# A linear-attention and ternary feed-forward block: the key bias written into the M bank by ScalarE instead of added by a matmul, and one feed_2 tile moved

### What does this kernel compute?

```python
def ref_block(x, ...):                       # x: 8 x 1024 x 256
    q = elu(x @ Wq.T + bq) + 1; k = elu(x @ Wk.T + bk) + 1; v = x @ Wv.T + bv     # 16 heads of 16
    KV = einsum('bhsd,bhsm->bhmd', k, v)
    Z  = 1.0 / (einsum('bhsd,bhd->bhs', q, k.sum(axis=2)) + 1e-06)
    attn = einsum('bhsd,bhmd,bhs->bshm', q, KV, Z) @ Wo.T + bo
    x = layernorm(x + attn)
    h = layer_norm(x, ln1_g, ln1_b) @ ternary(w1).T + b1                         # 256 -> 1024
    h = layer_norm(gelu(h), ln2_g, ln2_b)
    return layernorm(x + h @ ternary(w2).T + b2)                                 # 1024 -> 256
```

### Which lines change?

From half 2 on the matmul that adds the key bias (`ones_r` by `bk_parts`) is left out. Instead ScalarE copies a tile `seed` of 128x512 (the bias of the keys plus 1 in every row, and zeros for the values) into the M bank, and the six matmuls of the key tile accumulate onto it: the first has start=False. TensorE waits for the new semaphore m_seeded, ScalarE, ahead of a write, for the bank's last drain. In TensorE's order feed_2's last tile of half n-2 now comes directly behind project_q, and key tile 0 between attend 1 and attend 2, so VectorE makes k_sb of tile 0 behind the second pair of attention rows. ScalarE writes seed 0 ahead of the first query chunk, seed 1 ahead of key tile 0's copies, seed 2 ahead of key tile 1's and seed 3 ahead of key tile 2's. The seed is loaded by one more DMA, and two more instructions of VectorE in half 0 finish it. bk_last and ce_rows lie in y2 now. Halves 0 and 1 keep the matmul.

```diff
@@ -163,13 +163,12 @@
         c1_parts = sb("c1_parts", [P, EC, 2], F32R)
         b1_lo = sb("b1_lo", [P, HC])
         bk_parts = sb("bk_parts", [P, E], F32R)
-        bk_last = sb("bk_last", [2, E])
+        seed = sb("seed", [P, 2 * E])
         row_sign = sb("row_sign", [2, 1])
         bv_all = sb("bv_all", [P, E])
         bo_all = sb("bo_all", [P, E])
         b2_all = sb("b2_all", [P, E])
         b1_all = sb("b1_all", [P, HC])
-        ce_rows = sb("ce_rows", [2, E])
         pick = sb("pick", [2, 2, P])
         c_all = sb("c_all", [P, E])
         e_all = sb("e_all", [P, E])
@@ -239,6 +238,8 @@
         wkv_raw = attn[:].rearrange("p t e -> p (t e)").rearrange("p (c e) -> p c e", c=EC)
         wo_raw = y2[:, 0, 0:EC, :]
         bk_row = y2[0:2, 1, NT - 1, :]
+        bk_last = y2[0:2, 1, 1, :]
+        ce_rows = y2[0:2, 1, 0, :]
         w1_raw = g[:, 0:4, :].rearrange("p a s -> p (a s)")
         w2_raw = g[:, 4:8, :].rearrange("p a s -> p (a s)")
 
@@ -270,6 +271,9 @@
         exp_q_made = sem("exp_q_made")
         q_made = sem("q_made")
         exp_k_made = sem("exp_k_made")
+        bk_all_loaded = sem("bk_all_loaded")
+        seed_made = sem("seed_made")
+        m_seeded = sem("m_seeded")
         state_summed = sem("state_summed")
         state_step = sem("state_step")
         kv_made = sem("kv_made")
@@ -327,6 +331,7 @@
             sp.dma_start(wo_raw, wo).then_inc(w_loaded[2], 16)
             load_x(Half(0))
             load_x(Half(1))
+            sp.dma_start(seed[:, 0:E], bk.rearrange("(a e) -> a e", a=1).to_broadcast([P, E])).then_inc(bk_all_loaded, 16)
             sp.wait_ge(xt_made, 2)
             load_xt(Half(3))
 
@@ -574,6 +579,18 @@
                 if first:
                     pe.wait_ge(prep, PREP_BK)
                 pe.matmul(M[bank][:, 0:E], ones_r[:], bk_parts[:], start=False, stop=True).then_inc(m_filled, 1)
+
+            def project_seeded_kv(h, t, mu):
+
+                _, bank = mu.take()
+                pe.wait_ge(m_seeded, h.ahead(-4).at(NT, t + 1))
+                k = 0
+                for xt, w in ((xt_hi, wkv_hi), (xt_lo, wkv_hi), (xt_hi, wkv_lo)):
+                    for ec in range(EC):
+                        mm = pe.matmul(M[bank][:], xt[:, ec, t * P:t * P + P], w[:, ec], start=False,
+                                       stop=(k == 3 * EC - 1), skip_group_check=True)
+                        k += 1
+                mm.then_inc(m_filled, 1)
 
             def sum_state(h, kv_drained, tiles=range(NT)):
 
@@ -735,7 +752,7 @@
                 pe.wait_ge(t_drained, u)
                 pe.wait_ge(prep, PREP_PICK)
                 for i in range(2):
-                    mm = pe.matmul(T[bank][:, i * E:i * E + E], pick[:, i], ce_rows[:], start=True, stop=True)
+                    mm = pe.matmul(T[bank][:, i * E:i * E + E], pick[:, i], ce_rows, start=True, stop=True)
                 mm.then_inc(t_filled, 1)
 
             def half(h):
@@ -744,18 +761,23 @@
                 if near:
                     pe.wait_ge(xt_made, h.at(1, 3))
                     project_q(h.ahead(2), 0, fu)
+                if h.n >= 2:
+                    feed_2(h.ahead(-2), NT - 1, mu)
+                else:
                     project_kv(0, mu)
                 attend(h, 0, tu)
                 attend(h, 1, tu)
                 if h.n == 0:
                     project_kv(1, mu)
-                if h.n >= 2:
-                    feed_2(h.ahead(-2), NT - 1, mu)
+                elif near and h.n >= 2:
+                    project_seeded_kv(h.ahead(2), 0, mu)
                 attend(h, 2, tu)
                 attend(h, 3, tu)
                 attn_drained = tu.first + tu.k
-                if near and h.n >= 1:
+                if h.n == 1:
                     project_kv(1, mu)
+                elif near and h.n >= 2:
+                    project_seeded_kv(h.ahead(2), 1, mu)
                 if near:
                     first_keys_drained = mu.first + mu.k
                 if h.n == 0:
@@ -777,7 +799,10 @@
                         turn_gelu(h.ahead(-1), 1, t, tu)
                 if near:
                     for t in range(2, NT):
-                        project_kv(t, mu)
+                        if h.n < 2:
+                            project_kv(t, mu)
+                        else:
+                            project_seeded_kv(h.ahead(2), t, mu)
                     kv_drained = mu.first + mu.k
                 if h.n == 0:
                     rows_u, rows_bank = tu.ahead(EC)
@@ -904,6 +929,12 @@
                 act.wait_ge(relu_k_made, h.at(NT, t + 1))
                 act.activation(exp_k[:, t % 2], exp_k[:, t % 2], ACT.Exp, scale=-1.0).then_inc(exp_k_made, 1)
 
+            def seed_keys(h, t):
+
+                u, bank = m_uses(h).ahead(1 + t)
+                act.wait_ge(m_drained, u - 1)
+                act.activation(M[bank][:], seed[:], ACT.Identity).then_inc(m_seeded, 1)
+
             def make_gelu(h, j, fu):
                 u, bank = fu.take()
                 act.wait_ge(f_filled, u + 1)
@@ -960,16 +991,23 @@
                 for t in range(NT + (h.n == 0)):
                     tu.take()
                 if near:
+                    if h.n >= 2:
+                        seed_keys(h, 0)
                     exps_q(h.ahead(2), 0, fu)
+                    if h.n >= 2:
+                        mu.take()
+                        seed_keys(h, 1)
                     keys_values(h.ahead(2), 0, mu)
-                if h.n >= 2:
-                    mu.take()
                 hi_parts(a_hi_made, at_hi, tu)
                 for t in range(OT + NT * late):
                     tu.take()
                 if near:
+                    if h.n >= 2:
+                        seed_keys(h, 2)
                     keys_values(h.ahead(2), 1, mu)
                     exps_q(h.ahead(2), 1, fu)
+                    if h.n >= 2:
+                        seed_keys(h, 3)
                     keys_values(h.ahead(2), 2, mu)
                     keys_values(h.ahead(2), 3, mu)
                 hi_parts(h_hi_made, ht_hi, tu, scale="g1")
@@ -985,6 +1023,8 @@
                     if j >= 1:
                         make_g_hi(h, j - 1)
                 make_g_hi(h, HC - 1)
+                if h.n == 1:
+                    act.wait_ge(seed_made, 2)
                 if h.n < NH - 3:
                     act.activation(table[:, 1:2], ones[:, 0:1], ACT.Exp)
 
@@ -1234,10 +1274,10 @@
 
             dve.wait_ge(setup_made, SETUP)
             done(dve.tensor_copy(bk_parts[0:2, :], bk_row))
-            done(dve.tensor_scalar(bk_last[:], bk_row, ident[0:2, 1:2], None, ALU.mult))
+            done(dve.tensor_scalar(bk_last, bk_row, ident[0:2, 1:2], None, ALU.mult))
             done(dve.tensor_tensor(row_sign[:], ident[0:2, 0:1], ident[0:2, 1:2], ALU.subtract))
             settled()
-            done(dve.scalar_tensor_tensor(bk_parts[0:2, :], f32(bk_parts[0:2, :]), row_sign[:], bk_last[:], ALU.mult,
+            done(dve.scalar_tensor_tensor(bk_parts[0:2, :], f32(bk_parts[0:2, :]), row_sign[:], bk_last, ALU.mult,
                                           ALU.add))
             assert steps[0] == PREP_BK
             dve.wait_ge(xt_loaded[1], 16)
@@ -1337,7 +1377,7 @@
             def make_ce_rows(tu):
                 u, bank = tu.take()
                 dve.wait_ge(t_filled, u + 1)
-                dve.tensor_copy(ce_rows[:], T[bank][0:2, 0:E]).then_inc(t_drained, 1)
+                dve.tensor_copy(ce_rows, T[bank][0:2, 0:E]).then_inc(t_drained, 1)
 
             def make_ce(tu):
                 u, bank = tu.take()
@@ -1352,12 +1392,14 @@
                 tu, mu, fu = t_uses(h), m_uses(h), f_uses(h)
                 near, late = h.n < NH - 2, h.n >= 1
                 make_attn(h, tu, 0)
-                if near:
+                if h.n < 2:
                     make_k(h.ahead(2), 0, mu)
-                if h.n >= 2:
+                else:
                     make_y2(h.ahead(-2), NT - 1, mu)
                 make_attn(h, tu, 2)
                 if near:
+                    if h.n >= 2:
+                        make_k(h.ahead(2), 0, mu)
                     make_q(h.ahead(2), 0, fu)
                 if h.n == 0:
                     make_b1(tu)
@@ -1393,6 +1435,9 @@
                     make_kv(h.ahead(2))
                 if h.n == 0:
                     x_lo(h.ahead(3), xt_hi, xt_lo)
+                    dve.wait_ge(bk_all_loaded, 16)
+                    dve.tensor_scalar(seed[:, 0:E], seed[:, 0:E], 1.0, None, ALU.add).then_inc(seed_made, 1)
+                    dve.memset(seed[:, E:2 * E], 0.0).then_inc(seed_made, 1)
                 for j in range(HC):
                     if late and j == 0:
                         make_y2(h.ahead(-1), 0, mu)
```

### What does the profiler show before the change?

One profiled execution on the slowest core, in us unless ns is written; L12 is line 12 of the kernel. 1 busy time (PEld: TensorE's weight loads), 2 busy tenths in 40 slices (PEclk: granted clock), 3 DMA queues, 4 the chain that ended last, 5 costly groups with the idle time before them and its releaser, 6 DMA issues.

```text
span 605.5 us, 12215 instructions
## 1 busy us (share of the span) xinstructions
PE 591.7 (98%) x3898; PEld 527.6 (87%) x3898; DVE 520.8 (86%) x1340; ACT 385.5 (64%) x660; POOL 401.4 (66%) x569
## 2 busy tenths in 40 slices
PE   9999999999999999999999999999999999999995
PEld 7886898989989898998989999898998989897785
DVE  4887889878988889878998789987898888888997
ACT  6747758574776847577684775757477584714661
POOL 1478249195783948669395775939578394898483
PEclk9999999999999999999999999999999999999999
DMA  8402010002002030100203011030200102000002
GB/s 317 141 23 69 2 36 36 35 2 88 18 11 93 0 104 0 69 35 0 104 0 104 0 56 48 0 104 0 94 10 16 56 1 71 0 36 2 35 1 106
DMA packets 8673, 29.09 MB, mean 48 GB/s; under 512 B 1090, under 2 KB 1732, under 8 KB 8388
## 3 DMA queue, kind: packets, MB, share of 16 engines
q1 hardware_dynamic: 8352, 28.45, 13.3%
q10 hardware_dynamic: 292, 0.28, 0.1%
HBM read 20.33 MB, written 8.39 MB: 47 GB/s over the span
## 4 chain that ended last, share of the span: by engine, by line
PE 83%; DVE 7%; POOL 4%; ACT 3%; issue 2%; DMA 1%; SPq 0%; POOLq 0%; DVEq 0%
PE F L637 17%; PE M L658 17%; PE M L572 12%; PE T L534 11%; PE T L613 7%; PE F L558 6%; PE state L587 4%; PE T L601 4%; PE T L545 2%; POOL g L402 1%; POOL g L399 1%; DVE g_lo L1195 1%; PE M L576 1%; DVE st L1114 1%; DMA attn<-in_wkv 1%
## 5 line engine op out<-in xcount | busy, mean ns | idle before, releaser
L912 ACT ACTIVATE g<-F,b_all,step 128x512 f32<-128x512 f32 x128 | 99.6, 778 | 51.4 <-PE F L637 51.0
L1195 DVE SCALAR_TENSOR_TENSOR g_lo<-g,vec,g_hi 128x512 fp32r<-128x512 f32 x128 | 113.5, 889 | 19.6 <-ACT g_hi L917 18.9
L658 PE MATMUL M<-w_t,g_hi 128*128 128x256 f32 x496 | 124.8, 289 | 1.2 <-DVE g_lo L1195 0.6
L658 PE MATMUL M<-w_t,g_lo 128*128 128x256 f32 x496 | 121.5, 281 | 0.0
L637 PE MATMUL F<-at_hi,w_t 128*128 128x512 f32 x240 | 100.2, 418 | 0.5 <-ACT g L912 0.5
L658 PEld LDWEIGHTS M<-w_t,g_hi 128*128 128x128 f32 x496 | 93.2, 188 | 3.4 <-DVE g_lo L1195 1.0
L637 PE MATMUL F<-at_lo,w_t 128*128 128x512 f32 x240 | 95.0, 396 | 0.0
L658 PEld LDWEIGHTS M<-w_t,g_lo 128*128 128x128 f32 x496 | 93.6, 189 | 1.2
L917 ACT ACTIVATE g_hi<-g,vec 128x512 fp32r<-128x512 f32 x128 | 89.8, 714 | 0.0
L1114 DVE BATCH_NORM_STATS2 st<-T 128x6 f32<-128x512 f32 x128 | 87.0, 686 | 1.1 <-PE T L534 1.1
L453 POOL TENSOR_TENSOR r<-var,minus_half 128x4 f32<-128x4 f32 x16 | 16.8, 1047 | 103.9 <-DVE var L1148 103.9
(11 more groups left out here) (192 smaller groups left out, 1476.9 us busy)
## 6 DMA issues: line engine op xcount, KB each, us to landing
x_bo<-in_x SPq DMA_DIRECT2D x16, 512.0 KB, 3.3
xt_raw<-in_x_turned SPq DMA_DIRECT2D x15, 512.0 KB, 3.7
out<-y SPq DMA_DIRECT2D x15, 512.0 KB, 2.9
g<-in_w SPq DMA_DIRECT2D x2, 1024.0 KB, 9.2
xt_raw<-in_x_turned SPq DMA_DIRECT2D x2, 256.0 KB, 3.7
attn<-in_wkv SPq DMA_DIRECT2D x1, 512.0 KB, 5.3
y<-in_wq ACTq DMA_DIRECT2D x1, 256.0 KB, 3.7
y<-in_wo SPq DMA_DIRECT2D x1, 256.0 KB, 10.8
```

Of the source, the lines that this page charges most:

```text
L658: mm = pe.matmul(rows[:, 0:E], part[:, h.par, j, t * P:t * P + P], w2_t[:, j], start=(j == 0 and part is g_hi), stop=(j == HC - 1 and part ...
L912: act.activation(g[:, j], F[bank][:], ACT.Gelu, scale=step[:, 0:1], bias=b1_all[:, j:j + 1]).then_inc(gelu_made, 1)
L1195: dve.scalar_tensor_tensor(g_lo[:, h.par, j], g[:, j], vcol("g2", j), f32(g_hi[:, h.par, j]), ALU.mult, ALU.subtract).then_inc(g_lo_made, 1)
```

### What were the times without the change?

| | |
|---|---|
| time, median of 3 | 607.3 us (607.04 to 607.37) |
| the profiled execution: its time, its span | 607.25 us, 605.5 us |
| TensorE busy (matmul) | 591.7 us, 98% |
| VectorE busy | 520.8 us, 86% |
| ScalarE busy | 385.5 us, 64% |
| GpSimd busy | 401.4 us, 66% |
| mean granted TensorE clock | 0.999 |

### What did the forecast say?

The prediction took TensorE alone to bound the kernel where the change acts. Removed matmuls save 5.6 us and new waits cost 0.9 us: 607.3 - 5.6 + 0.9 = 602.6 us, range 601.3 to 604.8.

### What happened to the run time?

The edit hardly moved the run time (-0.16%).

| | before | after |
|---|---|---|
| time, median of 20 runs each | 607.25 us (606.73 to 607.76) | 606.30 us (605.56 to 606.86) |
| ratio after/before | | 0.9984, 95% interval 0.9977 to 0.9991 |
| span of the profiled execution | 605.5 us | 604.7 us |
| TensorE matmuls, busy | 3898, 591.7 us | 3850, 589.9 us |
| ScalarE busy | 385.5 us | 411.1 us |

The kernel became 0.95 us (0.16%) faster, where 4.7 us were forecast, and the time lies above the forecast range, which ended at 604.8 us. The 48 matmuls are gone, and ScalarE has the 48 writes of `seed`.

A forecast was written before the change was run, and what follows sets the result against it.

The forecast's parts named there:

- TensorE alone to set the pace: Between 200 and 500 us TensorE alone bounds the kernel, so a matmul taken from it shortens the time unless a new wait appears.
- The bias matmul: Key tiles of halves 2 to 13: shown with 279 ns, 0.12 us in the chain; 48 x 0.117 = 5.6 us saved.
- ScalarE had room: ScalarE's 48 added writes, about 0.6 to 0.7 us each, mostly fit into idle time ahead of at_hi and key tile 2.
- Seed 2: Third bias write of a half: delays the next k_sb by 0.6 us, nearly all swallowed by VectorE's idle 0.55 us before y1.
- the price of the new waits: Allowances in twelve halves: 12 x 0.15 = 1.8 us, half of it counted as likely, 0.9 us.
- Seed 1: Bias write behind feed_2's drain and y2 row: ends at 284.9 us, just when TensorE wants it; 0.1 us per half allowed.
- a draw: The bias write ahead of key tile 1 was forecast to end at 284.9 us, just when TensorE wants it.
- turn_z's second bank: TensorE reaches the transposes of z 0.24 us earlier, the bank drained only some 0.4 us ahead; another 0.05 us allowed.
- The length of a half: Each half of the loop was taken as about 28.6 us, with 0.47 us of bias matmuls removed from it.

### Why the forecast of 602.6 us was wrong

**The cause of what was measured.** The change takes 48 matmuls of 0.117 us, 5.6 us, out of TensorE's stream, and the kernel gets 0.95 us faster (607.25 to 606.30 us, ratio 0.9984, 0.9977 to 0.9991). Most of the rest comes back as short waits of TensorE. Though busy 299.96 of 300 us between 200 and 500 us, it had little time in hand: in the kernel before, VectorE's attention rows were ready only 0.12 us, and the bank for the second chunk of turn_z (the transposes of z) only 0.16 us, ahead of the weight loads that need them, and 0.23 us, two bias matmuls, went out of the stretch ahead of each. The third wait is new: key tile 1 asks for seed 1, the copy that ScalarE may write into the M bank only when VectorE has made the y2 row out of it. That the removal itself is good and that VectorE's drains take most of it back is shown by a pair of runs. With less work in VectorE's attention rows and in one of its bn_stats (the lighter VectorE, below), the changed kernel took 603.27 us, 3.86 us less than before; the kernel before, with the same work left out, took 607.13 us, exactly as without. So 0.95 us turned into 3.86 by relieving an engine whose relief was worth nothing before the change. The last 1.7 us of the 5.6 did not come back by it.

**What held.** The forecast took TensorE alone to set the pace before the change, and it did: the lighter VectorE brought nothing there. The bias matmul costs 0.12 us in the chain of waits and not the 0.28 us of its row. ScalarE had room: the four writes take 0.58 to 0.61 us each, and with feed_2's y2 row moved ahead of the attention rows, so that seed 1 came in time, a steady half lasted 35.703 us, as long as with neither seeds nor bias matmul in the same order. Seed 2 was swallowed by VectorE's idle 0.55 us ahead of y1. The new order alone made no difference that can be measured: with the bias matmul kept in it 607.38 us against 607.03.

**The step that failed: the price of the new waits, put at 0.9 us in the sum; the trace shows 4.6 us.** The forecast allowed 0.1 us a half for seed 1 and 0.05 us for turn_z and counted half of it; it put the delay by seed 2 at nearly nothing and named no other wait. Between the half's start and project_o TensorE needed 131.43 us in halves 2 to 13 before and 131.58 us after, though 2.81 us of matmuls were gone. From project_o through turn_z 0.96 of 2.81 us came back. The feed-forward part behind it lost 0.36 us and the last stretch, behind half 13, 0.28 us. Term by term:

- *Seed 1, 0.1 us a half allowed and only half of it counted.* It took 0.19 us in a steady half (those from half 3 on) and 0.71 us in half 2, 2.7 us in all. The forecast put the seed's end at 284.9 us and TensorE's asking for it at the same time. The seed's end was read off the rows of the engines, TensorE's asking off the chain of waits, and the two do not agree: in the trace of the kernel before, the chain has key tile 1 start at 285.02 us and its row at 284.77. That is 0.25 us, more than the margin; taken off the rows, with the 0.12 us of one bias matmul gone, TensorE would have been seen to ask at 284.65, well ahead of the seed. The attend pair and the first matmuls of key tile 1, before and then after (there the half starts 0.13 us later on the trace's clock):

```profile
283.93 1.09 PE L601 MATMUL T<-kv,q_t 128*128 128x136 f32 x8
284.77 0.72 PE L572 MATMUL M<-wkv_hi,xt_hi 128*128 128x512 f32 x2
```

```profile
283.95 1.09 PE L618 MATMUL T<-kv,q_t 128*128 128x136 f32 x8
284.97 0.72 PE L590 MATMUL M<-wkv_hi,xt_hi 128*128 128x512 f32 x2
```

  In the changed kernel TensorE would have started key tile 1 at about 284.79 us, 0.84 us behind the attend pair as before; the seed ended at 284.91, counted from the half's start some 0.1 us earlier than forecast, and key tile 1 started at 284.97. And a wait that the forecast itself saw as a draw was counted at half.
- *Half 2 was taken for a steady half.* VectorE comes out of half 1 later: its last g_lo ends 5.0 us behind the first row of half 2 and 4.4 us behind that of a steady half, so y2 and with it seed 1 are 0.5 us later. Half 2 became 0.33 us longer, 36.26 after 35.93 us.
- *The attention rows ahead of their transposes: not in the sum, and no reason given.* The forecast followed the new instructions, not the old waits that the removed matmul had covered. With the bias matmul left out and nothing else changed, the kernel took 604.78 us against 607.03, 2.25 us of 5.6, and the eight transposes took 0.99 instead of 0.87 us in the chain, their weight loads waiting 0.33 us for VectorE's attention rows. In the changed kernel this wait is hidden behind the one for seed 1. With the y2 row ahead of the attention rows the seed came in time in a steady half, the time fell by about 0.9 us to 605.16 us, and the transposes took 1.00 us instead.
- *turn_z's second bank: 0.05 us allowed, 0.10 us measured,* 1.17 us in all. The forecast had the bank free some 0.4 us ahead of TensorE. By the rows of the kernel before, the bn_stats that frees it ends at 297.55 us and the weight loads of the second chunk begin at 297.71 (the fifth of the eight, 0.44 us behind the first), so it was 0.16 us, less than the 0.24 us by which the forecast had TensorE come earlier:

```profile
296.86 0.69 DVE L1114 BATCH_NORM_STATS2 st<-T 128x6 f32<-128x512 f32 x1
297.27 0.91 PEld L545 LDWEIGHTS T<-ident,z 128*128 128x128 f32 x8
```

  The wait stayed within 0.03 us of that in each kernel without the bias matmul, seeds or not, and fell only to 1.00 us with the lighter VectorE. The chain that frees the bank goes from project_o through y1, the power that GpSimd computes (1.02 us), z and a bn_stats; with the lighter VectorE z waited 0.28 us for GpSimd, so VectorE alone does not set it.
- *The ends: not in the sum.* TensorE reaches half 14's sixteen gelu transposes earlier and waits there 0.28 us longer; a bn_stats of VectorE ends ahead of them in the chain of the changed kernel:

```profile
531.18 0.62 DVE st L1154
531.80 0.14 issue
531.94 1.22 PE T L539 x8
```

  Of the 0.36 us of the feed-forward part 0.33 lie in the last group of a half, four transposes, up to the start of the next half (4.58 us in twelve halves, 4.25 before). They are not spread over the halves: at the four turns of the loop of two halves this group takes 0.40 to 0.49 us instead of 0.35, in all 0.30 us, and 0.03 us fall on half 12. The kernel with the bias matmul left out and nothing else changed shows a smaller part of it (4.40 us), the one with the lighter VectorE all of it (4.58 us), and every kernel that keeps the bias matmul none (4.25 us). What TensorE waits for there was not tried, and the cause stays open.

The length of a half was given as 28.6 us and is 35.93; nothing in the sum hung on it.

The view of TensorE's waits shows little of this. For the seed, in halves 2 to 13, it has one wait of 0.5 us among the matmuls and four of together 1.1 us among the weight loads, against 2.7 us by the distances of the starts. The Trainium skill says in "Perfetto Trace Analysis", section "Tensor Engine Instruction (MATMUL, LD_WEIGHTS)", that the profiler estimates a matmul's end from its size and does not observe it, and that the wait for a semaphore lies ahead of the window shown. The traces here agree: matmuls of 512 columns stand with 0.39 us each and start 0.23 us apart, so that a stop of up to about 0.16 us leaves no gap.

Half 2 also started 0.3 us later in the profile of the changed kernel (97.67 us behind TensorE's first matmul, 97.38 before). One profile can't put that down to the change: in three kernels whose programs are the same up to there (before, with the bias matmul left out from half 2 on, with the lighter VectorE from half 2 on) this start lay at 97.38, 97.89 and 97.06 us.

### What carries over to other kernels?

An engine that is busy all the time is not one with slack around it: before counting what a shorter stream brings, list for each of its groups when the awaited result arrives and when the group asks, both as starts of rows in the same trace; a removal is worth no more than the margin up to the next such wait. Here that was about half of the 0.47 us a half: 0.25 us remained with the bias matmul left out and nothing put in its place. When a wait is forecast as a draw, count it in full, and look for the next one behind it: taking the first away (the y2 row moved) gave back only 0.09 of 0.19 us a half. Moving an addition from a full engine to one with time to spare is free only if that engine can start early enough, which here depended on a bank that VectorE freed behind other work.

### What did the runs show of the hardware?

ScalarE wrote a tile of 128x512 from SBUF into a PSUM bank in 0.58 to 0.61 us, less than its copy with a scale of a tile of the same size within SBUF (g_hi, 0.71 us), and TensorE started onto it 0.06 us behind the row's end (284.91 to 284.97 us). Six matmuls onto a seeded bank took 1.39 us, as six onto an empty one. The Trainium skill, "PSUM — Partial Sum Buffer", section "The four PSUM rules", says that writes of ScalarE leave the bits alone by which a matmul adds or overwrites, so that a seed counts only where an earlier matmul left them set. That fits the kernel's layout, with the bias in the columns that feed_2's rows or the keys used before and zeros in the others. No run here shows the rule itself, as none tried another layout.
